# First chunk's preparation placed between the groups of a layernorm-statistics sweep, with one tile per group moved to ScalarE in every third group

## What was changed

- The first four landings are requested before the weights; the weights come at the third group. The landings lie in other buffers, since `work`, `soft`, `xn` and `delta[:, 0]` now hold the first chunk's preparation during the sweep.
- In 18 of the 64 groups (10, 13, ... 61) VectorE does no tile of its own: TensorE turns all four and ScalarE squares all four. In the rest it is one and three, as before.
- VectorE takes the maximum of a group's squares with one tensor_reduce over all its tiles, where there was a scan of halves for each tile; its own maximum and minimum are tensor_reduce too.
- From the ninth group on, a tile's rows are read so that a partition gets four successive rows of 2 KB (`x_rows`), where it got four rows from 256 KB apart.
- Deviations of the core's own rows are formed after 8 groups; the weights' scale and rounding, and all of the first chunk's preparation without the fp8 scale, run at set places between the groups. The maximum of the normalised values is formed as the root of the largest square over variance, in three parts (8, 54, 64 groups).
- When the fp8 scale is known, it goes onto `BT` (64 columns) instead of onto `xn`. The scaling and the power-of-two pass of the first `xnT`, the step pass and the bias rows come at and behind the first scan.

```diff
+NO_OWN = tuple(range(10, 64, 3))
+PART_A, PART_B = 8, 54
+PE_EARLY = {4: ["WxT", "WdtT"], 6: ["wmaxT"], 8: ["wmaxB"], 10: ["wT0", "wT1"], 12: ["wT2", "wT3"],
+            17: ["xnT0", "xnT1"], 19: ["xnT2", "xnT3"], 21: ["dbl"], 23: ["BT", "pre0"], 25: ["pre1"],
+            29: ["pre2"], 31: ["pre3"], 38: ["turn0", "turn1"], 40: ["turn2", "turn3"]}
+ACT_EARLY = {2: ["magnitude"], 5: ["WxT", "WdtT"], 11: ["wT0", "wT1"], 12: ["std"], 13: ["wT2", "wT3"],
+             15: ["norm0", "norm1"], 16: ["norm2", "norm3"], 18: ["xnT0", "xnT1"], 20: ["xnT2", "xnT3"],
+             22: ["dbl"], 24: ["BT", "abs0", "exp0"], 25: ["log0"], 26: ["abs1", "exp1"], 27: ["whole0", "log1"],
+             29: ["whole1"], 30: ["abs2", "exp2"], 31: ["log2"], 32: ["abs3", "exp3"], 33: ["whole2", "log3"],
+             35: ["whole3"]}
+DVE_EARLY = {4: ["wmax"], 7: ["wmax_row"], 9: ["w_scale"], 10: ["part_A"], 13: ["rstd"], 14: ["w_power"],
+             15: ["w_step"], 16: ["diagonal"], 26: ["sum0"], 28: ["lost0", "sum1"], 30: ["lost1"],
+             32: ["sum2"], 34: ["lost2", "sum3"], 36: ["lost3"], 39: ["turn0", "turn1"], 41: ["turn2", "turn3"],
+             57: ["part_B"]}
...
+    x_rows = u.rearrange("b (h p i) d -> (b h) p i d", h=halves, p=P)
...
-        landing = [work[:, 0], work[:, 1], avals[:, 0], avals[:, 1], h[:, 0]]
+        landing = [avals[:, 0], avals[:, 1], h[:, 0], h[:, 1], h[:, 2]]
+        scalars = [GROUP - (g not in NO_OWN) for g in range(groups)]
...
+                source = x_dram if grp < chunks else x_rows
+                sp.dma_start(landing[j], source[grp]).then_inc(stat_x[j], 16)
...
             for b in range(groups):
-                for tile in range(OWN_TILES, NC):
-                    moment(b, tile)
+                for k in range(scalars[b]):
+                    moment(b, k)
                     if b + 1 < groups:
-                        if tile == OWN_TILES:
+                        if k == 0:
                             copy_folds(b + 1)
-                        if tile == NC - FOLD_LATE:
+                        if k == scalars[b] - 1:
                             copy_means(b + 1)
+                for name in ACT_EARLY.get(b, []):
+                    early(name)
             a.preload_act_table(ACT.Sqrt)
-            act.wait_ge(std_asked, 1)
-            a.activation(tmp2, tmp, ACT.Sqrt).then_inc(std_ready, 1)
-            a.activation(root, top_square, ACT.Sqrt).then_inc(std_ready, 1)
+            act.wait_ge(ratio_ready, 1)
+            a.activation(root[:, 0:1], highest[:, 5:6], ACT.Sqrt).then_inc(root_ready, 1)
             a.preload_act_table_set("natural_log_exp_and_others")
-            act.wait_ge(rstd_ready, 1)
-            for i in range(NC):
-                normalise(0, 0, i)
-            for name in FIRST_TURN + ["dbl", "BT"]:
-                event("pro", 0, name, 0, 0)
-            for what in ("abs", "exp", "log", "whole"):
-                for i in range(NC):
-                    event("pro", 0, f"{what}{i}", 0, 0)
-            act.wait_ge(Wx_scaled, 2)
-            a.activation(xn[:, :, :], xn[:, :, :], ACT.Copy, scale=scales[:, 2:3]).then_inc(xn_scaled, 1)
+            act.wait_ge(delta_ready, 2)
+            act.wait_ge(own_done, OWN[groups])
+            for c in range(NC):
+                decay(0, 0, 0, c)
...
+            def own_tile(b):
+                index, x = OWN[b], landing[b % LANDINGS][:, 0]
+                dve.wait_ge(stat_x[b % LANDINGS], b // LANDINGS * 16 + 16)
+                v.bn_stats(own_stats[:, index], x)
+                v.tensor_reduce(own_max[:, index:index + 1], x, AX_X, ALU.max)
+                v.tensor_reduce(own_min[:, index:index + 1], x, AX_X, ALU.min).then_inc(own_done, 1)
+            def square_tiles(b):
+                dve.wait_ge(moments_ready, SC[b + 1])
+                v.tensor_reduce(top_square[:, SC[b]:SC[b + 1]], squares(b)[:, 0:scalars[b]], AX_X,
+                                ALU.max).then_inc(squares_used, 1)
+            dve.wait_ge(zeroed, 1)
+            for b in range(groups):
+                if b not in NO_OWN:
+                    own_tile(b)
+                if b >= SQ_LATE:
+                    square_tiles(b - SQ_LATE)
+                for name in DVE_EARLY.get(b, []):
+                    early(name)
...
+            ratios(PART_B, groups, 4)
+            link(v.tensor_reduce(highest[:, 5:6], highest, AX_X, ALU.max))
+            dve.sem_inc(ratio_ready, 1)
+            dve.wait_ge(root_ready, 1)
+            link(v.tensor_scalar(root[:, 0:1], root[:, 0:1], 1e-30, None, ALU.max))
+            link(v.reciprocal(root[:, 1:2], root[:, 0:1]))
+            link(v.scalar_tensor_tensor(root[:, 1:2], root[:, 1:2], highest[:, 5:6], root[:, 0:1], ALU.mult, ALU.add))
+            v.tensor_scalar(amax2[:, 0:1], root[:, 1:2], 0.5, None, ALU.mult).then_inc(amax_ready, 1)
+            maximum_row("amaxT")
...
+            dve.wait_ge(BT_ready, 1)
+            v.tensor_scalar(BT[:, 0], BT[:, 0], scales[:, 2:3], None, ALU.mult).then_inc(BT_scaled, 1)
...
+            v.tensor_scalar(xnT[:, 0], xnT[:, 0], scales[:, 2:3], None, ALU.mult).then_inc(Wx_scaled, 1)
...
+                        if kind == "first" and slot == 0:
+                            dve.wait_ge(Wx_scaled, 2)
+                            v.tensor_scalar(xq[:, 0].bitcast(U16), upper_half(xnT[:, 0]), EXPONENT_HIGH, None,
+                                            ALU.bitwise_and).then_inc(power_ready, NC)
+                        if kind == "first" and slot == 1:
+                            step(0, 0)
+                        if kind == "first" and slot == 5:
+                            bias_rows()
...
             def turn_folds(b):
                 pe.wait_ge(stat_x[b % LANDINGS], b // LANDINGS * 16 + 16)
                 wait(pe, folds_copied, b - NC + 1)
-                for tile in range(OWN_TILES, NC):
-                    k = tile - OWN_TILES
+                for k in range(scalars[b]):
+                    tile = GROUP - scalars[b] + k
```

More of the change, by code:

```diff
@@ L192, in build, with by_group @@
         scales = sb("scales", [P, 8])
-        landing = [work[:, 0], work[:, 1], avals[:, 0], avals[:, 1], h[:, 0]]
-        stats = bT[:, 0].rearrange("p i d -> p (i d)")[:, 0:tiles * 6].rearrange("p (t s) -> p t s", s=6)
+        landing = [avals[:, 0], avals[:, 1], h[:, 0], h[:, 1], h[:, 2]]
         groups = tiles // GROUP
[L198 to L216, removed]
+        scalars = [GROUP - (g not in NO_OWN) for g in range(groups)]
+        SC = [sum(scalars[:g]) for g in range(groups + 1)]
+        OWN = [g * GROUP - SC[g] for g in range(groups + 1)]
+        flat = [bT[:, j].rearrange("p i d -> p (i d)") for j in range(2)]
+        own_stats = flat[0][:, 0:6 * groups].rearrange("p (t s) -> p t s", s=6)
+        squared = flat[0][:, 384:640]
+        top_square = flat[0][:, 640:896]
+        negmean = flat[0][:, 896:1152]
+        own_max = flat[0][:, 1152:1216]
+        own_min = flat[0][:, 1216:1280]
+        own_sum = flat[0][:, 1280:1344]
+        own_var = flat[0][:, 1344:1408]
+        own_gap = flat[0][:, 1408:1472]
+        own_top = flat[0][:, 1472:1536]
+        var = flat[1][:, 0:256]
+        ratio = flat[1][:, 256:512]
+        mine = chunks * NC
+        my_var = flat[1][:, 512:512 + mine]
+        my_mean = flat[1][:, 544:544 + mine]
+        my_std = flat[1][:, 576:576 + mine]
+        my_tmp = flat[1][:, 608:608 + mine]
+        highest = flat[1][:, 640:646]
+        root = flat[1][:, 648:652]
+        folds = [xt[:, 2, 0], xt[:, 2, 1]]
+        def by_group(t):
+            return t.rearrange("p (g t) -> p g t", t=GROUP)
+        w_in = work[:, 0]
         ones = duT[:, 1, 0, 0:P]
@@ L220, in build, with squares @@
         bias_hi = duT[0:2, 1, 2]
[L221 to L231, removed]
+        Wx_in = soft[0:RANK + 2 * NS, 0, :]
+        Wdt_in = soft[:, 1, 0:NC * RANK].rearrange("p (c r) -> p c r", c=NC)
+        wTf = work[:, 1]
+        def squares(b):
+            return (xnT[:, 1], delta[:, 1], h[:, 3], h[:, 4])[b % SQ_GROUPS]
         Y = [psum(f"Y{i}", [P, D]) for i in range(NC)]
@@ L323, in _ @@
         def _(sp):
[L325 to L330, removed]
@@ L343, in _ @@
-            for K in range(2):
-                sp.dma_start(xt[:, K], x_dram[K]).then_inc(x_loaded[K], 16)
+                if grp == WEIGHTS_AT:
+                    sp.dma_start(w_in, weight.rearrange("(j p) d -> p j d", p=P)).then_inc(consts_loaded, 16)
+                    sp.dma_start(Wx_in, W_x).then_inc(consts_loaded, 16)
+                    sp.dma_start(Wdt_in, W_dt.rearrange("(c p) r -> p c r", p=P)).then_inc(consts_loaded, 16)
+                    sp.dma_start(Aneg[:, :, :], log_A.rearrange("(c p) n -> p c n", p=P)).then_inc(consts_loaded, 16)
+                    with nc.allow_non_contiguous_dma(reason="two vectors of 512 numbers, a column for each block"):
+                        sp.dma_start(Dcol[:, :], D_param.rearrange("(c p) -> p c", p=P)).then_inc(consts_loaded, 16)
```

(140 more changed lines are left out.)

339 lines of the change are left out of this document (126 added, 213 removed).

## The program it belongs to

```python
xn = layernorm(u)                              # u: 32 x 1024 x 512, eps 1e-5
def ssm(u, W_x, W_dt, b_dt, log_A, D_param):
    x_dbl = u @ W_x.T                          # 64 + 16 + 16 columns
    delta_r, Bm, Cm = split(x_dbl, [64, 80])
    delta = softplus(delta_r @ W_dt.T + b_dt)
    A_bar = exp(delta[..., None] * -exp(log_A))
    b_el = delta[..., None] * Bm[:, :, None, :] * u[..., None]
    h = scan(h_t = A_bar_t * h_(t-1) + b_el_t) # over 1024 steps, 512 x 16 states
    return einsum('bldn,bln->bld', h, Cm) + u * D_param
def fake_quant_fp8(t):
    scale = 448.0 / max(abs(t).max(), 1e-12)   # one scale for the tensor
    return (t * scale).astype(float8_e4m3fn) / scale
out = u + ssm(xn) + fake_quant_fp8(xn) @ fake_quant_fp8(weight).T + bias
```

## Baseline

| | us |
|---|---|
| median of the runs | 1100.07 |
| the profiled execution | 1104.2 |
| its span on the slowest core (core 2) | 1102.4 |
| spans of all cores | 1092.5 to 1102.4 |

### Its profile

One profiled execution on the slowest core, in us unless ns is written; L12 is line 12 of the kernel. 1 busy time (PEld: TensorE's weight loads), 2 busy tenths in 40 slices (PEclk: granted clock), 3 DMA queues, 4 the chain that ended last, 5 costly groups with the idle time before them and its releaser, 6 DMA issues.

```text
span 1102.4 us, 17484 instructions; the slowest of 8 cores (1092.5 to 1102.4 us)
## 1 busy us (share of the span) xinstructions
PE 883.6 (80%) x6107; PEld 741.5 (67%) x6107; DVE 997.1 (90%) x1299; ACT 925.7 (84%) x1751; POOL 709.7 (64%) x315
## 2 busy tenths in 40 slices
PE   3697679893558887888889878888987888897997
PEld 3696678893246676677667666766766676776875
DVE  4999999999779899889989988998998899889987
ACT  1768857775479999899999979999997999999884
POOL 1000000000049899699979978997997799799996
PEclk9859866665769999999999999999999999999999
DMA  8999989993101211231331132113113211311311
GB/s 241 258 277 300 311 253 278 264 278 110 30 10 39 78 45 51 70 88 40 82 83 48 44 82 78 39 51 123 39 42 84 79 48 44 83 39 40 96 59 58
DMA packets 63245, 120.25 MB, mean 109 GB/s; under 512 B 5075, under 2 KB 5075, under 8 KB 63158
## 3 DMA queue, kind: packets, MB, share of 16 engines
q1 hardware_dynamic: 63158, 119.13, 37.4%
HBM read 110.47 MB, written 8.65 MB: 108 GB/s over the span
## 4 chain that ended last, share of the span: by engine, by line
PE 35%; ACT 26%; DVE 20%; issue 9%; DMA 6%; POOL 3%; SPq 0%; DVEq 0%; POOLq 0%; ACTq 0%
PE BP L1065 11%; ACT bT L517 10%; ACT avals L593 9%; PE Y L1026 7%; DVE h L872 6%; PE Y L984 5%; DVE xt L659 3%; DMA h<-in_L_attn_u 3%; PE Y L1043 2%; PE M L944 2%; POOL h L440 2%; DMA work<-in_L_attn_u 2%; DVE xnT L659 2%; PE BP L994 2%; DVE soft L800 2%
## 5 line engine op out<-in xcount | busy, mean ns | idle before, releaser
L440 POOL TENSOR_TENSOR h<-h,crep 128x1024 f32<-128x1024 f32 x256 | 603.3, 2391 | 83.8 <-DVE state L842 47.8
L1065 PE MATMUL BP<-ident,bT 128*128 128x128 f32 x2048 | 327.7, 283 | 99.9 <-DVE h L872 49.5
L517 ACT ACTIVATE bT<-duT,BT 128x512 f32<-128x512 f32 x512 | 363.8, 711 | 36.0 <-PE BP L1065 28.9
L1065 PEld LDWEIGHTS BP<-ident,bT 128*128 128x128 f32 x2048 | 229.8, 142 | 199.1 <-DVE h L872 107.4
L593 ACT ACTIVATE avals<-delta,Aneg 128x512 f32<-128x512 f32 x512 | 363.0, 710 | 0.0
L872 DVE TENSOR_TENSOR_SCAN h<-avals,state,BP 128x512 f32<-128x512 f32 x256 | 314.3, 1266 | 30.0 <-PE BP L1065 15.0
L872 DVE TENSOR_TENSOR_SCAN h<-avals,BP 128x512 f32<-128x512 f32 x256 | 304.7, 1211 | 35.7 <-ACT avals L593 23.6
L1026 PE MATMUL Y<-ident,h 128*128 128x128 f32 x2048 | 307.9, 274 | 2.8 <-POOL h L440 2.8
L1026 PEld LDWEIGHTS Y<-ident,h 128*128 128x128 f32 x2048 | 241.3, 141 | 3.5 <-POOL h L440 3.5
L410 POOL TENSOR_TENSOR delta<-soft,work 128x1024 f32<-128x1024 f32 x16 | 38.8, 2427 | 299.7 <-DVE work L808 299.7
L994 PEld LDWEIGHTS BP<-duT,h 128*128 128x128 f32 x384 | 69.0, 263 | 10.1 <-ACT h L533 10.1
(11 more groups left out here) (161 smaller groups left out, 1052.6 us busy)
## 6 DMA issues: line engine op xcount, KB each, us to landing
crep<-c_rows SPq DMA_DIRECT2D x128, 256.0 KB, 3.2
work<-in_L_attn_u SPq DMA_DIRECT2D x26, 1024.0 KB, 8.1
avals<-in_L_attn_u SPq DMA_DIRECT2D x26, 1024.0 KB, 8.3
h<-in_L_attn_u SPq DMA_DIRECT2D x12, 1024.0 KB, 8.3
xt<-in_L_attn_u SPq DMA_DIRECT2D x8, 1024.0 KB, 7.9
out<-xt SPq DMA_DIRECT2D x8, 1024.0 KB, 7.0
h<-in_L_ffn_weight SPq DMA_DIRECT2D x1, 1024.0 KB
c_rows<-dbl SPq DMA_DIRECT2D x8, 32.0 KB, 7.1
```

Source lines behind the costliest of these rows:

```text
L440: g.tensor_tensor(hn, hn, crep[:, step % NCREP].unsqueeze(1).to_broadcast([P, NC // 2, L]), ALU.mult).then_inc(prod_done, 1)
L517: ins = a.activation(bT[:, s % 2, i], duT[:, q, i], ACT.Copy, scale=BT[:, q, i, n:n + 1])
L1065: last = t.transpose(BP[unit % NBP][:, j * P:(j + 1) * P], bT[:, buffer, j, c * P:(c + 1) * P], ident[:, :])
```

## Expected

VectorE, TensorE at its lower clock and DMA were taken as near limits of the sweep, with a serial part behind. First scan 48 us earlier, 9 us given back: 1100 - 48 + 9 = 1061 us, 1040 to 1084 us in 8 of 10 cases.

## Measured

Faster: a run takes 2.3% less time than it did.

The changed kernel takes 1075.91 us (median of 4 runs, 1075.2 to 1077.09), where the kernel before takes 1100.34 us beside it: a ratio of 0.9769, 95% interval 0.9757 to 0.9781, or 24.4 us faster. The profiled executions differ by more: the slowest cores' spans are 1102.4 us before and 1074.5 us after, as the profiled execution of the kernel before took 1104.2 us, 3.9 us above its median.

A forecast was written before the change was run, and what follows sets the result against it.

The forecast's parts named there:

- What bounds the kernel there, and how long the serial part was: Sweep before the change: VectorE, TensorE at its lower clock and DMA near limits; first scan 52 us after the sweep.
- What remains behind the sweep: Between sweep end and first scan after the change: scale about 9 us and first inputs 3 us.
- What the first chunk pays back: VectorE in the first chunk: some 9 us given back for the passes of 2.7 us and their like.
- The sweep: Sweep after the change: taken as 245 us from near 11 us on, so ending at 256 us.
- What the moved work cost the sweep: VectorE in the sweep: 23 us of moved work beside about 202 us of its own.
- From the miss of the sweep to the miss of the time: First scan after the change: forecast at 268 us, 48 us earlier, with 9 us given back.
- The head start: Start of the sweep: near 11 us instead of 22 us, as the weights come behind the first landings.
- TensorE's clock: TensorE in the sweep: clock had 0.63 to 0.86, and more work for it should hold the clock up.
- The strongest way to the other side: TensorE at its lower level all sweep, four-tile groups the limit: sweep until 297 us, 1102 us; slower overall 0.04.
- Four tiles for ScalarE in every third group: In 18 sweep groups VectorE does only the long operation, 2.3 us a group against 3.5 in the other 46.

## Afterwards

### Why the time fell by 24 us and not by 39

The main cause of the gain is that the first chunk's preparation no longer stands alone behind the sweep. The changed kernel with all moved work put back behind the sweep, and nothing else different, took 1113.25 us against 1075.91 us. In means of the eight cores, placing that work between the groups shortened the way from the sweep's end to the first scan from 64.8 to 12.0 us and made the sweep end 16.0 us later (250.1 to 266.1 us): 36.8 us net, and 37.3 us measured. Against the kernel before, that placed-behind form is itself 12.9 us slower. Its sweep ends 9.9 us earlier, but the weights' work now stands in its serial part too (64.8 instead of 54.7 us), and 9 us of scaling and rounding have moved into the first chunk. These three make 9 us in the profiles; the rest is that the profiled execution of the kernel before was 3.9 us above its median.

Step by step, as the prediction had it:

- **What bounds the kernel there, and how long the serial part was.** It named VectorE, TensorE at its lower clock level and DMA as three near limits of the sweep, and put the first scan 52 us behind it. The trace has 55.0 us. Right within 3 us.
- **What remains behind the sweep.** It said 12 us (9 for the scale, 3 for the first inputs); it was 11.9 us on the slowest core. Right.
- **What the first chunk pays back.** It said 9 us; from the first scan to the end the slowest core took 8.2 us more (784.2 to 792.4). Right in size, but not in its parts: the pass on `xq` that was read as 2.71 us takes 0.67 us at its new place, as GpSimd isn't running beside it there, and the bias rows, 2.8 us before, take 5.6, as GpSimd is.
- **The sweep.** This step failed. The prediction took 245 us from 11 us on, so an end at 256 us; the sweep ran from 8.1 to 270.1 us, 262 us long. The 245 us stood there without a working, 20 us above VectorE's sum of 225 us (202 of its own and 23 moved). That sum was nearly right: VectorE was busy for 229 us, 202 us when all moved work is taken out, and 6 us of the rest are what four short operations lost beside GpSimd. What was mis-sized is the time in which VectorE waits: 33 us and not 20. With all moved work taken out of the sweep it still ended at 255.4 us, with VectorE idle for 37.5 of its last 235.4 us, where the chain ran over DMA (38%) and TensorE (33%). DMA was named as a limit and given no term: 64 landings of 1 MB at the 298 GB/s of the kernel before from 60 to 140 us are 225 us, an estimate, as long as VectorE's whole sum.
- **What the moved work cost the sweep.** The prediction had it only as 23 us in VectorE's sum. Between the kernel with that work behind the sweep and the changed kernel, VectorE got 27.6 us more inside the sweep; its holes took up 13 us, and 14.7 us went onto the length. In means of the cores, ScalarE's squares of the 12th group end 2.7 us later for it, those of the 21st 9.1, of the 44th 13.1 and of the last 14.4 us later. So nearly two thirds of the cost arises by the 21st group, where the weights' work and the normalised tiles stand. The work stands at fixed places in each engine's order, so where it comes while that engine is ahead it can fill a hole, and where it comes while the engine is behind it delays squares, landings and the next group; this account fits the chain of waits, and no run isolates it.
- **From the miss of the sweep to the miss of the time.** The first scan was forecast 48 us earlier (316 to 268 us) and came 36 us earlier (318.2 to 282.1 us). With 8 and not 9 us given back this makes 28 us less in the profiled executions, against 39 forecast, and 24.4 us in the medians, as the profiled execution of the kernel before was a long one.
- **The head start.** Predicted as 11 us, by the weights' loads coming behind the first landings; on the chip the first group came 14 us earlier, but only two landings are requested ahead of the weights, not the four that the list of changes names, and VectorE waited 9.3 us for the third, since SyncE was issuing the weights' small transfers. By the sixth group's squares, at 46.3 us in both kernels, the head start was gone. Putting the weights behind five landings took this wait away and opened another: 1075.02 us, no gain that can be measured. So this way does not bring the head start back; none was found that does.
- **TensorE's clock.** The prediction expected more work to hold it up. The granted clock was 0.80 to 0.87 over the sweep's stretches, where the kernel before had 0.58 to 0.84 and the one with all moved work behind the sweep 0.59 to 0.84. Those are the slowest cores; as means of all eight over the sweep it was 0.77 before, 0.80 with all moved work behind the sweep and 0.83 changed. Right. The strongest way to the other side, TensorE at its lower level of 1.2 GHz throughout and 1102 us, did not come. Its price was also added up wrongly: 279 us from 11 us on end at 290 and not at 297 us, which makes 1095 us. That the added work caused the higher clock fits all three traces but was not isolated.
- **Four tiles for ScalarE in every third group.** The prediction had this in the engines' sums and gave it no time of its own. Alone it is worth 4.9 us (1080.82 us without it), with the mean sweep end 7.8 us earlier.

Two suspects that the traces suggested explain little or nothing of the miss in the time. The rows' new layout, with 34486 packets instead of 63158 under 8 KB, is worth nothing that can be measured (1076.41 us with the old one). The collision of VectorE's four small `diagD` operations with GpSimd cost 4.8 us at the mean sweep end and, with the four moved by five groups, the mean span of the cores fell by 2.8 us; the time of the slowest core, 1074.66 us (1072.21 to 1078.66), cannot be told from the changed kernel's.

### What to carry to other kernels

Work moved out of a serial part into a stage where several engines take turns as the limit isn't free up to the busiest engine's idle time: here 27.6 us of it on VectorE cost 14.7 us, against 53 us saved behind the stage (65.3 to 11.9 us, slowest cores). Sum the engines and the DMA for a lower bound, then look at the chain of waits for who ends last. How much of added work comes out as length depends on where it stands: in means of the cores it was 16.0 of 27.8 us for all moved work, 7.8 of 19.8 us for one more tile of VectorE's own in 18 groups, and 4.8 of 6.1 us for the four operations beside GpSimd. Before placing a short VectorE operation, see whether GpSimd runs at that place.

### What the chip showed that was not expected

A VectorE tensor_scalar of 128x128 took 0.34 us alone and up to 4.24 us beside GpSimd's tensor_tensor of 128x2048 (4.08 us each): four of them 7.35 us instead of 1.1. The page "SBUF — State Buffer" of the Trainium skill, section "Who interferes with whom", states that such VectorE operations in a two-port mode and a GpSimd operation hold a shared port pair for a whole instruction while the other blocks. The trace agrees: GpSimd's passes ran from 88.44 to 92.52 and from 92.60 to 96.68 us; the first of the four operations began at 89.93 and ended at 92.60, the second ended at 96.77, and the last two took 0.34 us and less. All eight cores show the same pattern. The same page states that on this chip tensor_reduce never contends, and a reduction that overlapped the first pass took its usual 1.75 us.

In the first chunk the bias rows (timeline of the changed kernel) took 1.47 and 2.22 us where they took 0.47 and 0.41 before. GpSimd's products ran from 291.74 to 296.35 us; before, GpSimd did nothing at that place:

```profile
292.90 1.47 DVE L755 TENSOR_SCALAR duT<-duT,scales 2x512 f32<-2x512 f32 x1
294.41 2.22 DVE L756 CAST duT<-duT 2x512 fp32r<-2x512 f32 x1
```

Issuing small scattered loads held SyncE's queue for long: 3.50 us for the 128 x 64 numbers of log_A, 3.10 us for 512 numbers of D_param. Behind five landings they took 3.34 and 3.46 us, so these two cost the same at either place, while the load of the 1 MB of `weight` held the queue for 0.50 us at the first place and 3.25 us at the second. What stands behind them in the same queue, here a landing of 1 MB, starts that much later.
